# A delta-rule attention kernel with its slot table remade

## The edit

The eight stages move to slots 0, 2, 4, 5, 8, 9, 11 and 12. ScalarE copies the product of stages 2 and 6 (the H1 stages) out of PSUM as it is, where VectorE subtracted it from the base before; the next stage then adds its product to T0, which gives the same polynomial. The Gram matmuls move from slots 7 and 9 to 6 and 7, their VectorE readers from 7 and 9 to 7 and 8, the second half of the old-state product and its reader from 4 and 5 to 5 and 6, the KD scalings from 5 and 7 to 5 and 6. The output part is spread: its transposes and copies move from slots 8 and 10 to 12 and 13, its projection into slot 0 of the next chunk, its norm pieces to slots 1, 4, 5 and 10. GpSimd makes its two output powers later in its list.

```diff
-INV_AT = {1: 0, 3: 1, 4: 2, 6: 3, 8: 4, 10: 5, 12: 6, 13: 7}
+INV_AT = {0: 0, 2: 1, 4: 2, 5: 3, 8: 4, 9: 5, 11: 6, 12: 7}
...
-            return {"W0": (base, None, None), "W1": (base, None, None), "H": (base, base, T0), "H1": (base, T0, T1),
-                    "H2": (base, T1, (Y2, Y3)[k // 4])}[STAGES[k]]
+            return {"W0": (base, None, None), "W1": (base, None, None), "H": (base, base, T0), "H1": (None, T0, T1),
+                    "H2": (T0, T1, (Y2, Y3)[k // 4])}[STAGES[k]]
... tensor
+                        if k == 0 and norm_now:
+                            pe.wait_ge(ogt_sb, 2 * (i - 1))
+                            for h in range(NHEAD):
+                                mm = pe.matmul(PB[:, 0:P], OGT[:, h], WO[:, h], start=(h == 0), stop=(h == NHEAD - 1))
+                            mm.then_inc(wo_ps, 1)
-                        if k in (1, 4) and do_run:
-                            old_state(k // 4, run, rs, rc)
+                        if k in (1, 5) and do_run:
+                            old_state(k // 5, run, rs, rc)
-                        if k in (7, 9) and do_prep:
-                            gram(k // 9, c, sc, prep)
+                        if k in (6, 7) and do_prep:
+                            gram(k - 6, c, sc, prep)
-                        if k in (8, 10) and out_now:
-                            l = (k - 8) // 2
+                        if k in (12, 13) and out_now:
+                            l = k - 12
-                        if k in (8, 10) and gate_now:
-                            l = (k - 8) // 2
+                        if k in (7, 10) and gate_now:
+                            l = k // 10
-                        if k == 12 and out_now:
...
scalar
-                        if do_inv and k in INV_AT and INV_AT[k] in (0, 4):
+                        if do_inv and k in INV_AT and INV_AT[k] in (0, 2, 4, 6):
                             act.wait_ge(inv_ps, STEPS * invn + INV_AT[k] + 1)
-                            act.activation(WB[:, :, :], inv, ACT.Copy).then_inc(inv_sb, 1)
+                            to = WB if INV_AT[k] in (0, 4) else T1
+                            act.activation(to[:, :, :], inv, ACT.Copy).then_inc(inv_sb, 1)
-                        if k in (0, 1) and out_now:
+                        if k in (0, 4) and out_now:
-                        if k in (5, 7) and do_prep:
-                            l = k // 7
+                        if k in (5, 6) and do_prep:
+                            l = k - 5
...
vector
-                    dve.tensor_tensor(to[:, :, :], base[:, :, :], inv, ALU.subtract).then_inc(inv_sb, 1)
+                    dve.tensor_tensor(to[:, :, :], base[:, :, :], inv, ALU.subtract if STAGES[k] == "H" else ALU.add).then_inc(inv_sb, 1)
-                    if do_inv and k in INV_AT and INV_AT[k] not in (0, 4) and part == 0:
+                    if do_inv and k in INV_AT and INV_AT[k] not in (0, 2, 4, 6) and part == 0:
                         inv_out(invn, INV_AT[k])
-                    if do_inv and INV_AT.get(k) == 3 and part == 1:
+                    if do_inv and k == 6 and part == 0:
...
-                    if do_inv and INV_AT.get(k) == 7 and part == 1:
+                    if do_inv and k == 13 and part == 0:
...
-                    if k in (3, 5) and do_prep and part == 0:
-                        l = k // 5
+                    if k in (3, 4) and do_prep and part == 0:
+                        l = k - 3
...
-                    if k in (2, 5) and do_run:
-                        l = k // 5
+                    if k in (2, 6) and do_run:
+                        l = k // 6
...
-                    if k == 2 and out_now and part == 0:
+                    if k == 5 and out_now and part == 1:
...
-                    if k in (6, 8) and out_now:
-                        q, l = i - 2, (k - 6) // 2
+                    if k in (9, 10) and out_now:
+                        q, l = i - 2, k - 9
...
-                    if k in (7, 9) and do_prep:
-                        l = k // 9
+                    if k in (7, 8) and do_prep:
+                        l = k - 7
...
-                    if k == 13 and out_now and part == 1:
+                    if k == 1 and norm_now and part == 1:
...
-                    if k == 12 and do_prep and part == 1:
+                    if k == 11 and do_prep and part == 1:
                         dve.wait_ge(y1_sb, prep + 1)
                         flip(XB, Y1).then_inc(x1t_sb, 1)
```

More of the change, by code:

```diff
@@ L623, in program @@
                     next_x = c == 3 and known(i + 1, 1, NSC)
+                    norm_now = c == 3 and known(i - 2, 0, NSC)
                     for k in range(SLOTS):
@@ L732, in program @@
                             need(act, wo_ps, i - 2)
-                            for h in heads[k]:
+                            for h in heads[k // 4]:
                                 op = act.activation(OGT[:, h], OSB[:, h // 2, h % 2], ACT.Square, accum_out=SSO[:, h:h + 1])
@@ L762, in program @@
                             act.activation(OSB[:, rc], PA[:, 0:2], ACT.Copy).then_inc(o_sb, 1)
[L763 to L770, removed]
+                        if k in (7, 10) and gate_now:
+                            q, l = i - 1, k // 10
                             act.wait_ge(gate_ps, 2 * q + l + 1)
@@ L781, in program @@
                             op.then_inc(vp_sb, 1)
+                        if k in (12, 13) and out_now:
+                            q, l = i - 2, k - 12
+                            act.wait_ge(ogt_ps, 2 * q + l + 1)
+                            act.wait_ge(sso_sb, 2 * q + 2)
+                            to = OGT[:, :, 2 * CT * l:2 * CT * l + 2 * CT].rearrange("p h (c t) -> p c h t", c=2)
+                            act.activation(to, PB[:, :].rearrange("p (c h t) -> p c h t", c=2, h=NHEAD), ACT.Copy).then_inc(ogt_sb, 1)
                         j, jh, m = lagged(i, half, SLOTS * c + k - 3)
@@ L850, in group @@
                         dve.tensor_scalar(SSE[:, lanes[l]], SSR[:, c, lanes[l]], EPS_L2, None, ALU.add).then_inc(sse_sb, 1)
-                    if k in (3, 5) and do_prep and part == 1:
-                        l = k // 5
+                    if k in (3, 4) and do_prep and part == 1:
+                        l = k - 3
                         dve.wait_ge(sse_sb, 2 * prep + l + 1)
@@ L902, in group @@
                         dve.tensor_tensor(YL[:, :], PB[:, 0:P], XRES[:, half], ALU.add).then_inc(y_sb, 1)
-                    if k == 0 and norm_now and part == 0:
+                    if k == 4 and norm_now and part == 1:
                         dve.wait_ge(y_sb, i - 1)
                         dve.bn_stats(ST[:, :], YL[:, :]).then_inc(st_sb, 1)
-                    if k == 0 and norm_now and part == 1:
+                    if k == 5 and norm_now and part == 0:
                         dve.wait_ge(st_sb, i - 1)
@@ L909, in group @@
                         dve.bn_aggr(MV[:, :], ST[:, :]).then_inc(mv_sb, 1)
-                    if k == 1 and norm_now and part == 0:
+                    if k == 5 and norm_now and part == 1:
                         dve.wait_ge(mv_sb, 2 * (i - 2) + 1)
                         dve.tensor_scalar(MV[:, 1:2], MV[:, 1:2], EPS_LN, None, ALU.add).then_inc(mv_sb, 1)
-                    if k == 4 and norm_now and part == 1:
+                    if k == 10 and norm_now and part == 0:
                         q = i - 2
@@ L974, in program @@
                             pool.wait_ge(diag_sb, NBK * run + b + 1)
[L975 to L982, removed]
                     if do_prep:
@@ L997, in program @@
                             pool.tensor_tensor(EM[0:R, hs, R:P], E2[:, hs], over(earlier[:, R:P], [R, LH, CT], 1), ALU.mult).then_inc(em_sb, 1)
+                    if c == 3 and known(i - 2, 0, NSC):
+                        pool.wait_ge(mv_sb, 2 * (i - 1))
+                        need(pool, x1_sb, i - 2)
+                        pool.tensor_tensor(RS[:, :], MV[:, 1:2], mhalf[:, 0:1], ALU.pow).then_inc(rs_sb, 1)
+                    if c == 2 and known(i - 2, 0, NSC):
+                        pool.wait_ge(fa_sb, 2 * (i - 1))
+                        need(pool, og_sb, 2 * (i - 2))
+                        pool.tensor_tensor(FB[:, :], FA[:, :], mhalf[:, :], ALU.pow).then_inc(fb_sb, 1)
+                    if do_prep:
                         need(pool, vp_sb, 2 * prep)
```

## What the kernel has to compute

```python
def step(S, inp):
    qt, kt, vt, bt, gt = inp
    S = S * jnp.exp(gt)[..., None, None]
    for i in range(nh):                      # nh = 3
        ki, vi, bi = (kt[:, :, i], vt[:, :, i], bt[:, :, i])
        kS = jnp.einsum('bhd,bhde->bhe', ki, S)
        S = S + bi[..., None, None] * (ki[..., None] * (vi - kS)[:, :, None, :])
    o = jnp.einsum('bhd,bhde->bhe', qt, S)
    return (S, o)
...
o = o * jax.lax.rsqrt(jnp.mean(o * o, -1, keepdims=True) + 1e-05) * rms_weight
o = o * jax.nn.silu(gate)
return o.reshape(b, t, h * dv) @ Wo
```

## Baseline

| | us |
|---|---|
| time before, median of 3 runs | 8391.29 (8353.07 to 8394.54) |
| the profiled execution, its own time | 8395.38 |
| its span in the trace | 8393.3 |
| PE busy | 7601.8 |
| PE weight load busy | 6484.1 |
| DVE busy | 6505.2 |
| ACT busy | 5331.5 |
| POOL busy | 4114.8 |

### Profiler output for the unedited kernel

The page is one execution under the profiler, slowest core; times in us unless marked ns, Lnnn a source line. Parts: engine busy times, 40 slices in busy tenths (PEclk is TensorE's granted clock), DMA queues, the critical chain, the costliest instruction groups (busy, mean ns, idle before and its releaser), DMA issues. The chain is left out here.

```text
span 8393.3 us, 425998 instructions
## 1 busy us (share of the span) xinstructions
PE 7601.8 (91%) x155940; PEld 6484.1 (77%) x155940; DVE 6505.2 (78%) x22297; ACT 5331.5 (64%) x19575; POOL 4114.8 (49%) x6333
## 2 busy tenths in 40 slices
PE   4799999999999999999999999999999999979999
PEld 1688888888888888888888888888888888857777
DVE  3888888888888888888888888888888888623333
ACT  2666677766766666767666666766776676523333
POOL 0355555555555555555555555555555555511111
PEclk6799999999999999999999999999999999989999
DMA  2000000000000000000000000000000000010000
GB/s 87 6 10 9 10 10 10 10 9 9 10 9 10 9 10 9 10 9 9 10 9 10 9 9 10 9 9 9 10 10 9 9 10 9 8 31 8 10 7 8
DMA packets 283622, 97.66 MB, mean 12 GB/s; under 512 B 226096, under 2 KB 276544, under 8 KB 281152
## 3 DMA queue, kind: packets, MB, share of 16 engines
q1 hardware_dynamic: 281408, 68.93, 3.8%
HBM read 52.08 MB, written 16.78 MB: 8 GB/s over the span
## 5 line engine op out<-in xcount | busy, mean ns | idle before, releaser
L802 DVE SCALAR_TENSOR_TENSOR CY<-PP,CWV,CY 128x128 f32<-128x128 f32 x4608 | 1585.2, 344 | 102.4 <-ACT CY L721 18.0
L802 DVE SCALAR_TENSOR_TENSOR CY<-PP,CWK,CY 128x128 f32<-128x128 f32 x4608 | 1581.9, 343 | 97.6 <-ACT CY L721 26.9
L1014 POOL TENSOR_TENSOR UM<-U,C 32x256 f32<-32x256 f32 x1536 | 1104.7, 719 | 120.2 <-POOL UM L1014 23.1
L1007 POOL TENSOR_TENSOR Y<-U,C 32x256 f32<-32x256 f32 x768 | 554.0, 721 | 1224.1 <-DVE UQ L895 1183.9
L536 PE MATMUL PI<-T,WB 32*32 32x32 f32 x49152 | 750.2, 196 | 302.1 <-DVE T L811 297.3
L536 PEld LDWEIGHTS PI<-T,WB 32*32 32x32 f32 x49152 | 638.4, 110 | 466.8 <-issue 402.4
L516 PE MATMUL PP<-XT,WV 128*128 128x131 f32 x3072 | 741.5, 324 | 157.8 <-DVE CY L802 99.3
L516 PE MATMUL PP<-XT,WK 128*128 128x131 f32 x3072 | 783.5, 340 | 85.0 <-DVE CY L802 84.8
L721 ACT ACTIVATE CY<-PP,CWK 128x128 f32<-128x128 f32 x1536 | 563.1, 367 | 397.9 <-PE PP L516 387.6
L987 POOL TENSOR_TENSOR S<-R,BETA 96x4 f32<-96x4 f32 x512 | 101.3, 198 | 1421.7 <-DVE R L855 1421.7
L791 ACT ACTIVATE KQ<-CY 128x128 f32<-128x128 f32 x2048 | 738.7, 361 | 7.9
(11 more groups left out here) (228 smaller groups left out, 19287.5 us busy)
## 6 DMA issues: line engine op xcount, KB each, us to landing
EX<-exd SPq DMA_DIRECT2D x768, 32.0 KB, 2.2
exd<-EXS SPq DMA_DIRECT2D x16, 512.0 KB, 2.7
XR<-in_L_attn_x SPq DMA_DIRECT2D x65, 64.0 KB, 2.7
XL<-in_L_attn_x SPq DMA_DIRECT2D x16, 256.0 KB, 2.8
XRES<-in_L_attn_x SPq DMA_DIRECT2D x64, 64.0 KB, 2.7
x<-X SPq DMA_DIRECT2D x64, 64.0 KB, 1.6
XI<-x SPq DMA_DIRECT2D x16, 256.0 KB, 2.8
out<-OUT SPq DMA_DIRECT2D x16, 256.0 KB, 2.3
```

The lines of the kernel that those rows point to most:

```text
L802: dve.scalar_tensor_tensor(CY[:, m % RING], ptile(m)[:, s:s + P], taps_of(m)[:, s:s + 1], CY[:, m % RING], ALU.mult, ALU.add).then_inc(tap ...
L1007: pool.tensor_tensor(Y1[r, :, :], U[r, par, :, r], over(first[r, :], [BK, NHEAD, BK], 1), ALU.mult).then_inc(seed_sb, 1)
L1014: pool.tensor_tensor(UM[r, lv], U[r, par, :, r], over(merge[lv][r, :], [BK, NHEAD, BK], 1), ALU.mult).then_inc(made, 1)
```

## A guess before measuring

The prediction took VectorE to set the pace in the attention loop. Removing 209 us of its operations and 220 us of its waits, about 430 us together, gave 7960 us, between 7700 and 8220.

## Timing with the edit

Change in run time: +2.9%.

The changed kernel took 8614.06 us (median of 4 runs, 8607.55 to 8625.68), the kernel before 8381.37 us beside it: a ratio of 1.0287, with a 95% interval of 1.0259 to 1.0314. It is slower by about 233 us. The ratios in this text are those on record, with their intervals; the quotients of the medians differ from them by up to 0.3 points (1.0278 here). The profiled execution has a span of 8605.5 us.

What follows compares the result with a forecast made beforehand.

Steps and rivals of the forecast that it cites:

- VectorE, busy 3431 of 4000 us, sets the pace: In the attention loop, VectorE sets the pace, against ScalarE's 2770 us and the weight loads' 3227; its taps release projection banks.
- Two operations of 0.41 us leave VectorE, 209 us in all: Two of VectorE's six stage outputs per chunk go to ScalarE, saving 0.82 us per chunk, 209 us over 256 chunks.
- A third of the waits ahead of U, T, Y and FA goes, 220 us: VectorE's waits before these four operations, 660 us over 256 chunks, shrink by a third, gaining 220 us.
- Neighbouring stages (4, 5 and 8, 9 and 11, 12) still hand over at once: Stages in adjoining slots still pass results on directly, so not all waits go; no separate size given.
- The way to the other side: ScalarE's added copies delay its first tap, 8520 us: VectorE waits 1.3 us more per chunk, net 0.5 us lost, about 8520 us; slower by over 0.5% had chance 0.08.

## Looking back

### Why the prediction was wrong

The prediction was 7960 us, between 7700 and 8220; the kernel took 8614 us, 1.0287 of the one before (8381 us).

**The main cause of the measured outcome is the new places of the last four inversion stages**, slots 8, 9, 11, 12 in place of 8, 10, 12, 13, for their matmuls and for the copies and outputs behind them. With these four put back alone the ratio fell from 1.0287 to 1.0056; with the first four put back alone it was 1.0361, and with all eight back 1.0007. Two waits stand in the traces at these stages. The stage that moved from slot 10 to 9 had filled TensorE's time between the solve and the new-state matmuls while ScalarE copied the solve's result; without it TensorE stood still 0.55 us in every chunk (76.7 us in 4000, 0.0 before), about as much as its idle time grew (2.34 to 2.85 us per chunk). And VectorE takes the last stage's product in the slot in which TensorE makes it, which now comes right behind the read-out and new-state matmuls; it waited 1.10 us there in one chunk of the trace, and TensorE's waits for VectorE's taps rose from 0.64 to 0.85 us per chunk.

How these waits add up to the loss is not shown. Putting only the stage at slot 9 back to 10 removed the first wait and left the ratio at 1.0247, with an interval that overlaps the full change's. So most of the loss hangs on the last two stages, or on all three together, or the clock took back what the filled hole gave: it was 0.924 to 0.931 over these runs, and 0.939 to 0.941 with the full change. The clock is a rival path that stays open. With all eight stages back it was 0.955 to 0.962, and TensorE's busy time per chunk fell by 1.06 us (25.72 to 24.66), its idle time by 0.30. With the last four back in place of the first four, busy and idle time were each lower by about 0.3 us (25.30 and 2.47 against 25.56 and 2.81), with the mean clock at 0.96 and 0.95.

- *VectorE, busy 3431 of 4000 us, sets the pace.* This step failed. It set VectorE against ScalarE and the weight loads and left out TensorE's matmuls, 3662 us in the same row (their ends are modelled). With the gate multiplies back at 343 ns VectorE was busy 3317 us of 4000 in place of 3422 and the ratio was still 1.0230. With two operations per chunk put back on it, it was busy 3547 us and the kernel got faster (1.0193), at a clock of 0.949 to 0.955 in place of 0.939 to 0.941. The engines hand work to each other within a slot; what counted was the slots of the stages, and with them the order of the engines' lists. The Trainium skill, Perfetto Trace Analysis, section Identifying the Most-Contended Engine, says to take the engine of the highest occupancy as the one to relieve first, and to judge TensorE by its weight loads. By that it is VectorE at 86% (3431 of 4000 us, weight loads 81%). The runs do not bear this out, as the time did not follow VectorE's busy time per chunk: 23.4 us at a ratio of 1.0230, 24.8 at 1.0193, 24.0 at 1.0007 with the table back, and 23.7 before. But no run lowered that busy time with the table of before, so the rule was not tested by itself.
- *Two operations of 0.41 us leave VectorE, 209 us in all.* They left (T lines 578 to 281), but other operations grew by more. The gate multiplies, the sums of squares and the output's FA lines took 1.18 us per chunk and took 2.29 us after ((92.9+64.8+6.2+6.0)/144.5 and (180.6+105.3+15.9+19.4)/140), 1.1 us against the 0.82 saved. This cost stood in no term of the sum. It too moved the time little: with the output part and the gate back in their old slots the gate multiplies took 343 ns again, and the ratio was still 1.0230.
- *A third of the waits ahead of U, T, Y and FA goes, 220 us.* These are operations of VectorE: U multiplies the Gram products by a mask, T and Y are the stage outputs, FA belongs to the output part. The four waits did fall, from 2.58 to 1.82 us per chunk, 194 us over 256 chunks. But the waits ahead of the taps, the state update, the right-hand side (BZ) and the sums of squares (SSE) rose from 1.17 to 2.22 us per chunk, 269 us ((50.8+51.3+52.8+14.3)/144.5 and (56.4+46.2+92.1+34.1+28.7+53.6)/140). The sum counted waits that end and none that begin. That is the term that was mis-sized: put at 220 us of gain, it came out at 75 us of loss on VectorE, and TensorE's new 0.55 us per chunk, 141 us over 256 chunks, stood in it nowhere.
- *Neighbouring stages (4, 5 and 8, 9 and 11, 12) still hand over at once*, was taken only as a reason that not all waits would go. In the second half of the chunk it was a cost: Y rose from 75.0 to 130.2 us, and with the last four stages back in their old slots it was 48.1 us.
- *The way to the other side: ScalarE's added copies delay its first tap, 8520 us.* The side was right by another mechanism, and so by luck; the size, 0.5 us per chunk, was a little over half of the 0.9 measured. The wait of the taps for ScalarE was 44.4 us in 4000 before (16.2+9.8+18.4) and 52.6 after (14.7+11.2+26.7), nowhere near 1.3 us more per chunk. Taking the added copies off ScalarE gave back less than one point of 2.9, and not as a shorter wait: TensorE waited 111.1 us in 4000 ahead of the stages that read T with the copies on ScalarE, 115.4 with them back on VectorE, and 171.8 in the kernel before.

### What to carry to other kernels

In a software pipeline whose engines work through fixed lists, a small independent group of matmuls between a producer and its consumer is a filler: before moving it, ask what TensorE will do while the other engine copies the result. Waits that a new order removes have to be set against those that it makes, so write out the new neighbours on every engine, slot by slot, not only those of the busiest one. A high busy share doesn't prove that an engine sets the pace; giving it work back, or taking some off, is the test. And read the clock beside each ratio: here it differed from run to run, and what it did to the times was not separated from the waits.

### What the runs showed of the hardware

A gate multiply on VectorE, which reads two 128x128 tensors from SBUF, took 362 ns before, 343 ns with the output part put back, and 685 ns where it was moved beside GpSimd's long operations; the multiply U, whose first input is in PSUM, kept its time (552 and 547 ns). The timeline of the changed kernel around the gate multiplies (OG):

```profile
3640.40 0.88 DVE L887 SCALAR_TENSOR_TENSOR OG<-OSB,FB,GSIL 128x128 f32<-128x128 f32 x1
3640.41 0.72 POOL L1010 TENSOR_TENSOR Y<-U,C 32x256 f32<-32x256 f32 x1
3641.20 0.34 DVE L804 SCALAR_TENSOR_TENSOR CY<-PP,CWK,CY 128x128 f32<-128x128 f32 x1
3641.21 0.72 POOL L1012 TENSOR_TENSOR Y<-Y,C 96x256 f32<-96x256 f32 x1
3641.46 1.35 DVE L887 SCALAR_TENSOR_TENSOR OG<-OSB,FB,GSIL 128x128 f32<-128x128 f32 x2
3641.89 2.42 POOL L1017 TENSOR_TENSOR UM<-U,C 32x256 f32<-32x256 f32 x3
```

One OG takes 0.88 us beside a GpSimd operation of 0.72 us, while the tap between them, with one input in PSUM, keeps its 0.34. The Trainium skill, SBUF — State Buffer, section Who interferes with whom, states that a VectorE instruction with two SBUF inputs contends with a GpSimd instruction that reads SBUF. The trace agrees: the mean rose by 323 ns.

The granted clock fell in slots 5 and 6 of one chunk, behind the 0.91 us that TensorE stood still for T, ScalarE's copy of a stage's product, until 3603.14 us. Windows of the changed kernel (length, then PE, PEld, DVE, ACT, POOL busy us, clock, DMA):

```profile
3596.00:3603.00 7.00, 6.23 (x168) 5.36 (x168) 6.67 (x26) 6.12 (x31) 0.74 (x3) 1.00 0.01 4
3603.00:3608.00 5.00, 4.86 (x77) 4.52 (x78) 4.22 (x15) 3.98 (x14) 4.90 (x8) 0.66 0.10 18
3608.00:3622.00 14.00, 13.24 (x328) 11.64 (x328) 10.66 (x33) 8.28 (x27) 8.98 (x13) 1.00 0.02 5
```

It was 1.00 (2.4 GHz) around it and 0.66 on average in the 5 us, so part of them was at 1.2 GHz, and the second half of the old-state matmuls, which stands in them, took 1.91 us, where the first half at 3596.15 us, at a clock of 1.00, took 1.05. Over the stretch from 2000 to 6000 us the mean is the same as before within 0.01.
